# The first halves of two weights are issued ahead of x in the load queue

### Which function is being tuned?

```python
h = relu(layernorm(x))                       # x: 4096 x 512, all float32
q = h @ Wq.T + bq;  k = key @ Wk.T + bk;  v = value @ Wv.T + bv
s = (q @ k.T) / sqrt(4096) * adj             # adj: 4096 x 4096 of 0 and 1
s = where(abs(s) < 1e-5, -1e9, s)
out = x + (softmax(s) @ v) @ Wm.T + bm
```

### What does the change do?

SyncE issues the first half of Wm (512 KB) and the first half of Wv's first half (256 KB) before the four tiles of x (256 KB each), and no longer right behind them. What follows is issued in the order of before. No other engine's program is touched.

```diff
+                load_half(WM[0], 0)
+                load_half(WV[0], 0)
                 for t in range(T):
                     sp.dma_start(rows[:, 0, t, :], x[bass.ts(t, P), :]).then_inc(x_in[t], 16)
-                for half in range(2):
-                    load_half(WM[0], half)
-                    load_half(WV[0], half)
+                load_half(WM[0], 1)
+                load_half(WV[0], 1)
                 for i in (WQ, WK):
                     for half in range(2):
                         load_half(i, half)
```

### What does the profiler show before the change?

How to read it: one execution, slowest core, us unless ns; L and a number is a source line. 1 busy time by engine, 2 the same in 40 slices (tenths; PEclk the granted TensorE clock), 3 DMA queues, 4 the chain that set the end, 5 groups by cost and what they waited for, 6 DMA issues and landing times.

```text
span 255.4 us, 3002 instructions; the slowest of 8 cores (252.6 to 255.4 us)
## 1 busy us (share of the span) xinstructions
PE 246.3 (96%) x1132; PEld 201.2 (79%) x1132; DVE 158.3 (62%) x277; ACT 112.6 (44%) x185; POOL 0.8 (0%) x7
## 2 busy tenths in 40 slices
PE   7399999999999999999999999999999999999994
PEld 7258888788888888888878888888888888888883
DVE  2857795598998979888798565524253725223304
ACT  2048463424255153351339879464646464213100
POOL 1000000000000000000000000000000000000000
PEclk9869999999999999999999999999999999999999
DMA  6999964006164553823490045814040000000004
GB/s 160 258 331 314 294 250 164 3 0 251 77 263 148 250 200 128 326 98 155 121 353 18 3 164 177 272 47 164 3 164 0 0 3 0 0 0 3 0 0 164
DMA packets 6877, 34.01 MB, mean 133 GB/s; under 512 B 848, under 2 KB 848, under 8 KB 3664
## 3 DMA queue, kind: packets, MB, share of 16 engines
q1 hardware_dynamic: 6864, 33.83, 37.9%
HBM read 32.77 MB, written 1.05 MB: 132 GB/s over the span
## 4 chain that ended last, share of the span: by engine, by line
PE 93%; DMA 3%; SPq 1%; DVE 1%; DVEq 0%; issue 0%
PE acc L249 42%; PE work L249 42%; PE work L359 5%; DMA scores<-items 3%; PE acc L282 3%; DVE rows L685 1%; PE work L300 1%; SPq L216 1%; PE work L352 0%; PE acc L335 0%; DVEq L191 0%; SPq L197 0%; DVEq L684 0%
## 5 line engine op out<-in xcount | busy, mean ns | idle before, releaser
L249 PE MATMUL acc<-turned,parts 128*128 128x512 f32 x384 | 95.5, 399 | 0.0
L249 PE MATMUL work<-parts,hq 128*128 128x512 f32 x384 | 87.6, 390 | 0.0
L249 PEld LDWEIGHTS work<-parts,hq 128*128 128x128 f32 x384 | 72.1, 188 | 15.4 <-issue 0.5
L249 PEld LDWEIGHTS acc<-turned,parts 128*128 128x128 f32 x384 | 70.0, 188 | 13.9
L519 DVE TENSOR_TENSOR parts<-raw,parts 128x2048 fp32r<-128x2048 f32 (+2 forms) x24 | 40.9, 1711 | 12.6 <-ACT parts L422 12.6
L519 DVE TENSOR_TENSOR turned<-work,turned 128x512 fp32r<-128x512 f32 x32 | 21.9, 688 | 38.5 <-ACT turned L453 38.5
L485 ACT ACTIVATE penalty<-scores 128x512 f32<-128x512 f32 x32 | 20.3, 634 | 55.0 <-DVE scores L619 54.8
L453 ACT ACTIVATE turned<-work 128x512 fp32r<-128x512 f32 x32 | 18.9, 597 | 39.5 <-PE work L359 39.0
L422 ACT ACTIVATE parts<-raw 128x2048 fp32r<-128x2048 f32 (+2 forms) x24 | 34.4, 1441 | 0.3 <-DMA raw<-items 0.3
L619 DVE SCALAR_TENSOR_TENSOR scores<-work,c_col,rows 128x512 f32<-128x512 f32 x32 | 23.9, 748 | 11.6 <-PE work L249 11.6
L444 ACT ACTIVATE scores<-scores,neg_max 128x512 f32<-128x512 f32 x32 | 22.9, 716 | 0.2 <-DVE neg_max L637 0.2
(11 more groups left out here) (57 smaller groups left out, 109.1 us busy)
## 6 DMA issues: line engine op xcount, KB each, us to landing
raw<-items SPq DMA_DIRECT2D x17, 1024.0 KB, 7.7
rows<-adj_chunks SPq DMA_DIRECT2D x8, 1024.0 KB, 6.1
scores<-items SPq DMA_DIRECT2D x6, 512.0 KB, 10.4
rows<-x SPq DMA_DIRECT2D x4, 256.0 KB, 3.9
rows<-x SPq DMA_DIRECT2D x1, 1024.0 KB, 6.6
out<-rows SPq DMA_DIRECT2D x4, 256.0 KB, 2.2
scores<-items SPq DMA_DIRECT2D x2, 256.0 KB, 9.0
raw<-items SPq DMA_DIRECT2D x1, 512.0 KB, 6.7
```

What stands on the lines that cost most here:

```text
L249: last = nc.tensor.matmul(bank, w(a), m(b), start=start and n == 0, stop=stop and n == len(PARTS) - 1)
```

### How long did it take before?

| | before |
|---|---|
| time, median of 3 runs | 257.17 us (257.13 to 257.42) |
| profiled execution, span of the slowest core (core 4) | 255.4 us |
| span of the other cores | 252.6 to 255.1 us |
| TensorE busy | 246.3 us (96%) |
| VectorE busy | 158.3 us (62%) |
| ScalarE busy | 112.6 us (44%) |
| HBM read | 32.77 MB |

### What was expected?

TensorE was taken to set the end: transposes near 14.9 us, plus 4.9 at full clock and 2.1 for the lower clock, put q at 21.9, 0.6 us earlier. Forecast 256.6 us, range 255.3 to 257.9.

### What happened to the run time?

The edit hardly moved the run time (+0.34%).

The ratio of the times after to before is 1.0034, with a 95% interval of 1.0018 to 1.0050: the change made the kernel slower by about 0.9 us (0.0034 x 257.14). On some cores of some executions (of seven of the 16 after, of five of six in each run with a filled gap, and of all six with the longer chain in the changed order, whose median is therefore 280.32 us) the mean granted clock was 0.89 or lower; the ratio and the times leave those runs out, as well as one of 286.74 us of before, and for the experiments the mean span of the cores whose mean granted clock was above 0.97 is given.

A forecast was written before the change was run, and what follows sets the result against it.

The forecast's parts named there:

- when the transposes start: TensorE's transposes: x lands near 11 us, VectorE's chain adds 3.8, so they start near 14.9 instead of 17.83.
- from the transposes to q: Transposes and last twelve products of M: 4.9 us at full clock plus 2.1 for partly half speed; q at 21.9.
- a cap on the gain: VectorE normalises until about 16.4 and only then splits weights, holding the gain under 2 us even if the clock stays up.
- forecast gain of 0.6 us at q: q's start on TensorE: 21.9 us after the change, against about 22.5 before.
- The way to slower that the prediction named: Start of TensorE: x lands at 12, transposes and half the products at 0.50, q at 23.2; slower by over 0.2%: chance 0.22.
- the clock alone: Rival from the experiments, no chance given: only the clock slows the changed order; gaps filled, it is as fast or faster.

The follow-up runs named there:

- run with a filled gap: 8 more warm-up products: in the changed order ahead of the transposes, 256.79 us; in the order of before as 22 instead of 14, 256.30 us (one run each).
- the longer chain in the changed order: Six Newton steps instead of three for the reciprocal root, against the changed kernel: mean span 256.49 us, 1.50 us more.

### Why was the prediction wrong?

The forecast was 256.6 us, faster than before, in a range of 255.3 to 257.9 us. The kernel became slower, by a ratio of 1.0034 (1.0018 to 1.0050): 258.0 us against 257.1. TensorE's start runs in this order: warm-up products, two steps of the folded weight product M on the raw weights, transposes of the normalised x, the last steps of M on split weights, and then q, from which on nothing changed.

**The main cause.** With two weight halves (768 KB) ahead of it, x reaches VectorE 4 to 5 us later: on the slowest core the first statistics of x start at 8.72 instead of 3.77 us, the last at 11.80 instead of 7.41. Behind x stands VectorE's serial chain up to the first normalised tile, 3.8 us from the start of the last statistics in both orders, and the transposes can't start without it; behind the weight halves stands only TensorE's own work. Before, the chain ran hidden beside the wait for the weights and their products. Now it lies open: TensorE waits 4.26 us for it, about as long as it had waited for the weights (4.00). Lengthening this chain by about 1.8 us made the changed kernel 1.50 us slower in the mean span of its cores, and left the kernel of before where it was (-0.06 us). So the change moved the idle time to another place, where it hurts more.

**The steps that were right.** TensorE's start decides, and nothing behind q changes: from q's start to the end pass 233.06 us before and 232.98 us after. The halves did land about when the warm-up ended (the first products of the weights start at 7.86; on three of the eight cores they waited 0.5 to 1.5 us more). These products ran at the full clock, in 3.67 us where 3.2 were forecast, which cost nothing, since TensorE then had to wait for x anyway. And the clock did fall again in the new gap, from 1.00 to 0.50.

**The step that failed: when the transposes start.** The prediction let x land last near 11 us, added 3.8 us for VectorE's chain and got 14.9. The landing was nearly right: about 11.4 on the slowest core, 10.8 in the mean of the eight. What the sum put at nothing is the queue on VectorE: the last three tiles landed within about 1.2 us, but the statistics of each take 0.8 us, so those of the last tile began only at 11.80, 0.4 us after it had landed. Before, the last statistics had begun as their tile landed. The 3.8 us then came as forecast, and the first transpose started 0.2 us behind the first normalised tile, at 15.79: 0.9 us later than forecast (15.26 in the mean of the cores).

**The sum that was right by luck: from the transposes to q.** The prediction had 4.9 us at full clock plus 2.1 us for the lower clock, 7.0 in all; the slowest core took 7.13 us. But on that stretch the slowest core of before had taken 4.51 us at full clock, not 4.9, since each group of products starts before the end that the profile gives for the one ahead of it, and so the lower clock cost 2.6 us, not 2.1: the two errors cancel. VectorE's late weight splits don't show here, because the slow clock covers them. With 8 more warm-up products in the gap, the two cores that held the full clock still took 6.06 and 5.71 us, because the last steps of M waited 0.97 us for splits that VectorE could begin only after its late normalisation. Of the 2.4 us by which this stretch grew in the mean of the cores (6.94 against 4.50), a steady clock would thus give back only about 1.0. The prediction named VectorE only as a cap on the gain.

**What made slower come out.** On the slowest core, 0.9 us for x turns a forecast gain of 0.6 us at q into a loss; measured is a q at 22.92 instead of 22.34, where the prediction had put the q of before at 22.5. Over all cores it is worse, 22.21 instead of 21.09: the prediction took its baseline from the core with the latest q, with 6.46 us for the first products of the weights, while four of the eight had needed only about 5.3. The way to slower that the prediction named (x later, the transposes whole and half the products at 0.50, 257.9 us) is nearly what happened.

**Was it the clock alone?** No. With TensorE kept busier in the gap both orders gained, 1.07 us before and 0.8 us after, and the changed order stayed 1.1 us behind. Among the cores that then kept a mean granted clock above 0.996 it was 1.8 us behind (254.07 against 252.30 us). The Trainium skill, "TensorE: Matmul & The Clock Gate", section "HAM oscillation — how this bites in real kernels", describes a wait for a transfer that lets the clock drop, so that the next stretch of products starts at the lower level. The traces agree in both orders: 0.50 behind a wait of 4.00 us for the weights before, and 0.50 behind one of 4.26 us after, which is for VectorE and through it for x. On the slowest core the price was nearly the same, 2.8 us on the first products of the weights before (6.46 against 3.67) and 2.6 us on the transposes and last products after.

What stays open: what VectorE's late splits cost rests on two cores of one execution, the comparisons with the plain change cross two series of runs, no run removed x's delay while the weights stayed ahead, and no third order (the weights between the tiles of x) was run.

### What carries over to other kernels?

When loads share one queue, look at the work that stands behind each on the path, and not only at who reads first: here x has 3.8 us of VectorE's serial work behind it before TensorE can go on, and behind the weights TensorE goes on at once. A load that arrives in bunched pieces also queues on the engine that takes them one by one. A removed wait is a gain only if the next wait does not grow by as much; follow both chains to the point where they meet (here q's start) and add them up on all cores, not on the slowest alone.

### What did the runs show of the hardware?

The length of a rest alone did not tell whether the clock fell. With 22 warm-up products, a core that rested 2.63 us ran the next products at the full clock (3.67 us), while another rested 2.23 us, from 8.19 to 10.42, and began its products at a granted clock of 1.00, which fell to 0.50 only between 11.0 and 11.5 us, when TensorE was at work again; its products took 5.37 us. Also, on the slowest core the first 28 warm-up passes took 0.21 us each while the granted clock in the records reads 1.00; 16 passes of the same shape, put in some 10 us later, took 0.12 us each. At the very start the pace of the passes tells more than that column.
